# Four engine loops over batches 2 to 6, written out turn by turn

## The chip, the cores and the metric

One core of a Trainium2 chip. The metric is the device time of one execution in microseconds (us), of which the runs of a kernel give the median. The engines are TensorE (PE; PEld are its weight loads), VectorE (DVE), ScalarE (ACT), GpSimd (POOL) and SyncE (SP), which here issues all of the kernel's DMAs. Each engine has a sequencer that takes the engine's instructions in program order, does by itself the register, branch and semaphore instructions among them, and passes the others to the engine. Engines wait for one another through semaphores alone.

## What is computed

Two transformer-like layers on x of 8 batches x 256 tokens x 128 features, in float32:

```
# layer 0: causal attention with l2-normalised q and k, 16 heads of 64, one shared k and v
xn = ln(x, g_norm); q = xn @ Wq; k, v = split(xn @ Wkv)
k, v = with a null key and value (from cond) ahead of them
sim = l2norm(q) * q_scale @ (l2norm(k) * k_scale).T * 8 + bias_by_distance   # bias from a small network
y   = ln(softmax(causal, masked sim) @ v @ Wout, g_out)
# its mixture of experts: 8 experts of 256 hidden, top 2 of a router, and a shared expert
x   = x + sum_e w_e * ((y @ W1_e) * silu(y @ W3_e)) @ W2_e + shared(y)
# layer 1: a second mixture (8 experts of 64, top 2, leaky gates, a shared one), with logits from cond too
z   = moe1(x, cond)
x   = x + layernorm(z) * ln_g + ln_b       # the last block's attention has a capacity of 0 tokens here
```

## The kernel before

**Tiles and turns.** A batch has two tiles of 128 tokens; weights stay in SBUF (as high and low halves, so that three matmuls of one product give it in full precision, `split3`). Work is ordered by hand as a software pipeline over batches: turn b does the attention of batch b (`att`), the preparation of batch b+1 (`pre`: normalise, q, k, v), the first mixture of batch b-1 (`moe`), and the second mixture and the end of batch b-2 (`tail`). `parts(b)` (L94) says which of these four a turn has. There are ten turns, 0 to 9; turns 2 to 6 have all four, and `FULL` (L99) says so. Inside a turn, each engine goes through 16 steps, one per attention head h, and a list of conditions on h in its own `turn(b, has)` places the other parts' work between (PE L530, ACT L760, POOL L898, DVE L1229).

**Semaphores.** Every hand-over is a count that only grows. An engine waits for a count that is linear in b: `pe.wait_ge(p_ready, b * HEADS + h + 1)` and the like; `m_first(b)` (L111) and `d_use` (L123) give the counts of uses of the two shared PSUM banks `bank_m` and `bank_d`. On DVE a chain of small operations that read each other's results is linked by a semaphore of its own, step by step:

```
    def link(self, ins):                                             # L148
        self.k += 1
        ins.then_inc(self.sem, 1)
        self.eng.wait_ge(self.sem, self.b * self.per + self.k)       # L151
```

**The loops.** Turns 0 and 1 and turns 7 to 9 are written out: b is a number of Python's and every wait compares with a constant. Turns 2 to 6 are one loop in each of the four engines' programs (PE L658, ACT L847, POOL L953, DVE L1430): the turn's code stands once, b is a register, and the counts and the addresses that depend on the batch (`normalise_x` L1051, `take_mask` L1044, L1128) are computed from it by register operations ahead of the instructions that use them. At the end of a turn each engine adds one to its register and branches back, by itself; no barrier stands there. SP's program has no loop.

**Around a turn's edge.** The last work of a turn is expert 8's down product (PE `expert_down` L495, matmuls L501) and DVE's `add_expert` for it (L1184, acc, L1196). The next turn begins on PE with heads' transposes and scores, X1T (`tok_transposes` L464, L469: acc transposed into bank_d), values, and then LOG1 (`logits` L472, matmuls of `split3` L358 to L360 into bank_d), which reads yT_hi and yT_lo. Of these ACT writes yT_hi (`copy_hi` L752) and DVE yT_lo (`token_low` L1107, L1109). DVE's first work of a turn is `normalise_x` (L1054, xn), and `token_low` is its next. Three heads later PE does the output projection WO (`out_projection` L423, L427), whose result DVE normalises into yn (`output_stats` L1022, `output_scale` L1035, with the reciprocal root of L972 to L985); PE then transposes yn (L469). DVE's `normalise_values` (L1007: L1010, L1012) divides four heads' attention output into on; PE's `values` (L399, L410) of the next four heads waits for it, since it writes the same bank. POOL adds mask and bias for the next batch's heads (`mask_bias` L267, L270 and L271), squares q and scales it (L879, L887, L894).

Of the kernel before, what the change touches and what calls it, by code (L numbers as in the profile page):

```python
# [15 lines left out]
B, S, D = 8, 256, 128  # L16
# [77 lines left out]
def parts(b):  # L94

    return {"att": 0 <= b < B, "pre": b < B - 1, "moe": 1 <= b <= B, "tail": b >= 2}

FULL = {"att": True, "pre": True, "moe": True, "tail": True}  # L99
# [18 lines left out]
def m_use(name, b, has):  # L118

    return m_first(b) + m_order(has).index(name)  # L120
# [36 lines left out]
def build(nc, x_in, mask_in, split_in, down_in, rows_in, krows_in, cols_in, mats_in, sel_dram, rel_dram, out):  # L157
    with ExitStack() as ctx:
# [196 lines left out]
        def _(pe):  # L355
# [174 lines left out]
            def turn(b, has):  # L530
                att, pre, moe, tail = (has[n] for n in ("att", "pre", "moe", "tail"))
                m, m1 = b - 1, b - 2
                for h in range(HEADS):
                    if att and h == 0:
                        q_transposes(2, b, b, has)
                    ahead = h + LEAD
                    if att and ahead < HEADS:
                        scores(ahead, b, m_use(f"QP{ahead // 2}", b, has) if ahead % 2 == 0 else None)
                    if pre and ahead >= HEADS:
                        n = ahead - HEADS  # L540
                        scores(n, b + 1, m_use(("KT", "QP1")[n // 2], b, has) if n % 2 == 0 else None)
                    if moe and h == 2:
                        o_transposes(3, m, b, has)
                    if moe and h == 3:
                        out_projection(b, has)
                    if pre and h == 12:
                        k_transposes(b, has)
                    if isinstance(b, int) and b == 1 and h == 6:

                        pe.wait_ge(lo_split, PIECES)  # L550
                    if tail:
                        if h == 0:

                            tok_transposes("X1T", acc, None, m1)
                        if h == 1:
                            logits("LOG1", "wt", m1)
                        if h == 3:
                            weight_transposes(m1)
                    if pre and h == 1:
                        x_transposes(b, has)  # L560
                    if tail:
                        if h in (1, 2, 3):
                            gate_up(X0 + h - 1, m1)
                    if moe and h == 0:
                        values(HEADS - 1, m)
                    if moe and 6 < h < 6 + X0:
                        gate_up(h - 6, m)
                    if att:
                        p_transposes(h, b)
                    if moe and h == 6:  # L570
                        tok_transposes("YT", yn, yn_ready, m)
                    if att and h in PAIRS_AT:
                        q_transposes(PAIRS_AT[h], b, b, has)
                    if pre and h in FIRST_PAIRS_AT:
                        q_transposes(FIRST_PAIRS_AT[h], b + 1, b, has)
                    if tail:
                        if h in (3, 4):
                            weight_rows(h - 3, m1)
                        if h == 5:
                            layer1_down(m1)  # L580
                    if moe and 7 <= h < 7 + X0:
                        expert_down(h - 7, m)
                    if att and h == 1:
                        values(h - 1, b)
                    if pre and h in Q_AT:
                        q_round(Q_AT[h], b, has)
                    if pre and h == 6:
                        kv_round(b, has)
                    if att and h == 6:
                        values(h - 1, b)  # L590
                    if moe and h == 6:

                        logits("LOG0", "wr", m)
                        gate_up(0, m)
                    if att and h >= 1 and h not in (1, 6):
                        values(h - 1, b)
                    if att and h in (6, 10, 14):
                        o_transposes((h - 6) // 4, b, b, has)
# [50 lines left out]
            mm.then_inc(set_pe, 1)  # L649

            for b in (0, 1):
                if b == 1:

                    pe.wait_ge(set_dve, SET)
                    pe.wait_ge(sel_ready, 1)
                turn(b, parts(b))
            with pe.Fori(2, B - 1) as b:  # L658
                turn(b, FULL)
            for b in (B - 1, B, B + 1):  # L660
                turn(b, parts(b))

        @block.scalar
        def _(act):
# [95 lines left out]
            def turn(b, has):  # L760
                att, pre, moe, tail = (has[n] for n in ("att", "pre", "moe", "tail"))
                m, m1 = b - 1, b - 2
                for h in range(HEADS):
                    if att and h == 0:
                        copy_q(2, b, b, has)
                    if moe and h == 2:
                        copy_o(3, b, has)
                    if pre and h == 1:
                        copy_x(b, has)
                    if pre and h == 12:  # L770
                        copy_k(b, has)
                    if moe and h == 6:
                        copy_hi("YT", col("g_out"), m)
                    if moe and h == 7:
                        route_tanh(0, m)
                    if tail:
                        if h == 0:
                            copy_hi("X1T", 1.0, m1)
                        if h == 2:
                            route_tanh(1, m1)  # L780
                        if h == 3:
                            act.wait_ge(d_full, d_use("WT", m1) + 1)
                            nc.scalar.activation(wT_hi[:], bank_d[0:E, 0:S], ACT.Copy).then_inc(w_hi_ready, 1)
                        if h in (1, 2, 3):
                            gate_act(X0 + h - 1, m1)
                    if moe and 6 < h < 6 + X0:
                        gate_act(h - 6, m)
                    if att:
                        copy_pt(h, b)
                    if pre and 10 <= h < 10 + GROUPS:  # L790
                        q_high(h - 10, b)
                    if att and h in PAIRS_AT:
                        copy_q(PAIRS_AT[h], b, b, has)
                    if pre and h in FIRST_PAIRS_AT:
                        copy_q(FIRST_PAIRS_AT[h], b + 1, b, has)
                    if tail and h == 5:

                        act.wait_ge(d_full, d_use("DOWN", m1) + 1)
                        wait(act, out_stored, 16 * m1)
                        nc.scalar.activation(norm[:].rearrange("p t d -> p (t d)"), bank_d[:, 0:T * D],  # L800
                                             ACT.Copy).then_inc(d_free, 1)
                    if pre and h in Q_AT:
                        copy_q_round(Q_AT[h], b, has)
                    if pre and h == 6:
                        copy_kv(b, has)
                    if moe and h == 6:
                        gate_act(0, m)
                    if att and h in (6, 10, 14):
                        copy_o((h - 6) // 4, b, has)
                    ahead = h + LEAD  # L810
                    if att and ahead < HEADS:
                        exps(ahead, b)
                    if pre and ahead >= HEADS:
                        exps(ahead - HEADS, b + 1)
                    if piece_at(b, h) is not None:
                        split_hi(piece_at(b, h))
# [25 lines left out]
            q_high(3, -1)  # L842

            for b in (0, 1):
                turn(b, parts(b))
            with act.Fori(2, B - 1) as b:  # L847
                turn(b, FULL)
            for b in (B - 1, B, B + 1):
                turn(b, parts(b))  # L850

        @block.gpsimd
        def _(pool):
# [94 lines left out]
                    q_low(h // 2 + 1, -1)  # L948

            for b in (0, 1):
                turn(b, parts(b))
            with pool.Fori(2, B - 1) as b:  # L953
                turn(b, FULL)
            for b in (B - 1, B, B + 1):
                turn(b, parts(b))

        @block.vector
        def _(dve):
# [465 lines left out]
            V.tensor_copy(null_out[:], bank_u[:, 0:D]).then_inc(set_dve, 1)  # L1425

            for b in (0, 1):
                turn(b, parts(b))
            with dve.Fori(2, B - 1) as b:  # L1430
                turn(b, FULL)
            for b in (B - 1, B, B + 1):
                turn(b, parts(b))

# [49 lines left out]
```

## Time and profile before

| | us |
|---|---|
| median of 3 runs | 671.33 |
| lowest and highest run | 670.64, 674.66 |
| profiled execution, span from its first to its last instruction | 668.3 |

The profile is of one execution; the page gives its span and no other time, and what lies around the span shows as the distance of 3.0 us between it and the median. The page has the busy time of each engine, its course in 40 slices, DMA queues and the chain that ended last; further views answer by line, by stage and in order of time. In these views "issue" is idle time that ended with nothing the profile shows; L1430 is line 1430 of the kernel; a q behind an engine's name is its sequencer. Lengths of PE's matmuls are modelled at their ends, so distances between starts are the firmer numbers.

### The profile page before, as it was taken

The numbers are of one execution on the slowest core, as the hardware profiler recorded it, in microseconds if no ns is written. First come the engines' busy times: TensorE is split into PE (matmuls) and PEld (weight loads), VectorE is DVE, ScalarE is ACT, GpSimd is POOL, SyncE is SP. The second block draws the span as 40 slices with busy tenths as digits, with TensorE's granted clock in tenths as the row PEclk, the third lists the DMA queues.
The fourth block names the chain that finished last, engine by engine and source line by source line (L and its number), as shares of the span: only waits on it lengthen the run. The fifth ranks groups of instructions, "written<-read, shape, count | busy, mean of one in ns | idle before, by whom it ended". The sixth has DMA issues, their size and how long they took to land.

```text
span 668.3 us, 15072 instructions
## 1 busy us (share of the span) xinstructions
PE 589.3 (88%) x4580; PEld 558.0 (83%) x4580; DVE 489.5 (73%) x1937; ACT 348.8 (52%) x991; POOL 268.7 (40%) x383
## 2 busy tenths in 40 slices
PE   0747968889999999999999999998999999997974
PEld 0437868789999998999989989998999999996963
DVE  6598463388777977798678967897779867765863
ACT  1224766656755665556655675556556665531210
POOL 1247687725463454426351816263624500010010
PEclk9998977999999999999999999999989999997977
DMA  6080021000000000000000000000000000000000
GB/s 178 2 284 1 20 72 55 2 1 1 1 1 3 2 9 1 0 0 0 9 0 0 0 9 0 0 0 9 0 0 0 8 2 1 1 10 0 1 9 8
DMA packets 9066, 11.82 MB, mean 18 GB/s; under 512 B 664, under 2 KB 7080, under 8 KB 8880
## 3 DMA queue, kind: packets, MB, share of 16 engines
q1 hardware_dynamic: 9008, 11.19, 5.5%
q8 instruction: 19, 0.31, 0.2%
q14 instruction: 39, 0.32, 0.2%
HBM read 10.11 MB, written 1.07 MB: 17 GB/s over the span
## 4 chain that ended last, share of the span: by engine, by line
issue 34%; PE 30%; DVE 23%; POOL 7%; ACT 3%; DMA 2%; DVEq 1%; POOLq 0%; SPq 0%; ACTq 0%
PE bank_m L427 3%; DVE hid L1173 3%; PE bank_d L501 2%; DVE prob L1002 2%; DVE acc L1196 2%; POOL bias_b L270 2%; PE bank_pv L412 2%; PE bank_pv L411 2%; PE bank_s L386 1%; PE bank_pv L410 1%; PE bank_m L358 1%; PE bank_m L419 1%; PE bank_s L387 1%; PE bank_g L358 1%; PE bank_m L373 1%
## 5 line engine op out<-in xcount | busy, mean ns | idle before, releaser
L728 ACT ACTIVATE prob<-prob,s_min 128x129 f32<-128x129 f32 (+1 forms) x256 | 114.3, 449 | 85.8 <-DVE s_min L1002 85.8
L270 POOL TENSOR_TENSOR bias_b<-bias_all,mask_row 128x257 f32<-128x257 f32 x120 | 83.0, 692 | 62.4 <-DVE mask_row L1048 62.4
L1002 DVE CUSTOM_DVE_ANT_0 prob<-bank_s,bias_b 128x129 f32<-128x129 f32 (+1 forms) x256 | 81.2, 354 | 21.3 <-issue 18.1
L386 PE MATMUL bank_s<-kT_hi,qT 128*128 128x130 f32 (+1 forms) x256 | 78.9, 331 | 5.5 <-DVE kT_lo L1092 3.3
L501 PE MATMUL bank_d<-down,hid 128*128 128x128 f32 x576 | 76.7, 276 | 1.4 <-DVE acc L1196 1.1
L737 ACT ACTIVATE probT<-bank_pt 128x384 f32<-128x384 f32 x128 | 62.0, 484 | 26.3 <-PE bank_pt L397 25.8
L387 PE MATMUL bank_s<-kT_lo,qT 128*128 128x130 f32 (+1 forms) x256 | 74.4, 291 | 0.0
L501 PEld LDWEIGHTS bank_d<-down,hid 128*128 128x128 f32 x576 | 70.0, 192 | 3.0 <-DVE acc L1196 1.6
L887 POOL TENSOR_TENSOR q_raw<-q_raw,rn 128x512 f32<-128x512 f32 x32 | 33.6, 1050 | 94.6 <-DVE rn L985 94.6
L1173 DVE SCALAR_TENSOR_TENSOR hid<-act_g,bank_g 128x512 f32<-128x512 f32 x72 | 49.1, 682 | 26.9 <-ACT act_g L747 25.8
L1182 DVE TENSOR_TENSOR hid<-hid,bank_u 128x512 f32<-128x512 f32 x96 | 63.8, 665 | 3.3
L918 POOL TENSOR_TENSOR norm<-norm,krows 128x256 f32<-128x256 f32 x8 | 5.8, 727 | 144.0 <-DVE norm L1224 144.0
L358 PE MATMUL bank_g<-yT_hi,w_hi 128*128 128x256 f32 x184 | 58.5, 318 | 1.0 <-DVE hid L1173 0.5
L747 ACT ACTIVATE act_g<-bank_g 128x512 f32<-128x512 f32 x72 | 42.1, 584 | 32.2 <-PE bank_g L360 32.0
L386 PEld LDWEIGHTS bank_s<-kT_hi,qT 128*128 128x128 f32 x256 | 52.0, 203 | 7.7 <-DVE kT_lo L1092 3.1
L410 PE MATMUL bank_pv<-val,probT 128*128 128x64 f32 x256 | 45.6, 261 | 8.9 <-DVE on L1012 8.8
L410 PEld LDWEIGHTS bank_pv<-val,probT 128*128 128x128 f32 x256 | 41.4, 196 | 13.8 <-issue 10.8
L360 PE MATMUL bank_g<-yT_lo,w_hi 128*128 128x256 f32 x184 | 52.8, 287 | 0.0
L359 PE MATMUL bank_g<-yT_hi,w_lo 128*128 128x256 f32 x184 | 52.7, 287 | 0.0
L358 PE MATMUL bank_u<-yT_hi,w_hi 128*128 128x256 f32 x184 | 52.7, 287 | 0.0
L360 PE MATMUL bank_u<-yT_lo,w_hi 128*128 128x256 f32 x184 | 52.7, 286 | 0.0
L271 POOL TENSOR_TENSOR bias_b<-bias_all,mask_row 128x129 f32<-128x129 f32 x120 | 52.6, 439 | 0.0
(212 smaller groups left out, 1753.4 us busy)
## 6 DMA issues: line engine op xcount, KB each, us to landing
hid<-in_split SPq DMA_DIRECT2D x9, 295.0 KB, 2.8
bias_all<-bias_by_distance SPq DMA_DIRECT2D x4, 512.0 KB, 5.8
down<-in_down SPq DMA_DIRECT2D x1, 1984.0 KB, 11.3
out<-norm SPq DMA_DIRECT2D x8, 128.0 KB, 1.8
x_sb<-in_x SPq DMA_DIRECT2D x1, 896.0 KB, 9.9
bias_b<-in_split SPq DMA_DIRECT2D x1, 584.0 KB, 5.9
oT<-in_rows SPq DMA_DIRECT2D x1, 384.0 KB, 6.4
oT<-in_rows SPq DMA_DIRECT2D x1, 320.0 KB, 4.9
```

Source lines behind the costliest of these rows:

```text
L270: engine.tensor_tensor(bias_b[:, h, SB1:SB1 + S + 1], bias_all[:, h, :], mask_row[:, SB1:SB1 + S + 1], ALU.add)
L358: nc.tensor.matmul(dst, a_hi, b_hi, start=True, stop=False)
L360: return nc.tensor.matmul(dst, a_hi, b_lo, start=False, stop=True)
L386: nc.tensor.matmul(dst, q[:, t * P:(t + 1) * P], kT_hi[:, at:at + w], start=True, stop=False)
L387: mm = nc.tensor.matmul(dst, q[:, t * P:(t + 1) * P], kT_lo[:, at:at + w], start=False, stop=True)
L410: nc.tensor.matmul(out0, pt[:, 0:P], val[:, 0, :], start=True, stop=True)
L501: mm = nc.tensor.matmul(bank_d[:, t * D:(t + 1) * D], hid[:, h0:h0 + P], dn("w2", e * HC + c), start=(c == 0), stop=(c == HC - 1))
L728: i = nc.scalar.activation(p[:, at:at + w], p[:, at:at + w], ACT.Exp, scale=-1.0, bias=s_min[:, h % 4, t:t + 1], accum_out=s_sum[:, t, h:h ...
L737: nc.scalar.activation(probT[:, h % 2, :], bank_pt[:, 0:3 * P], ACT.Copy).then_inc(pt_copied, 1)
L1002: i = V.tensor_tensor_reduce(out=prob[:, h % 4, at:at + w], in0=bank_s[h % 2][:, at:at + w], in1=bias_b[:, h, at:at + w], scale=1.0, scala ...
L1173: i = V.scalar_tensor_tensor(out=h, in0=act_g[:, 0:w], scalar=1.0, in1=bank_g[:, 0:w], op0=ALU.add, op1=ALU.mult)
L1182: V.tensor_tensor(h, h, bank_u[:, 0:w], ALU.mult).then_inc(u_read, 1)
```

## The change

In each of the four engines' programs the split in three (turns 0 and 1, loop, turns 7 to 9) becomes one Python loop over all ten turns. The instructions that compute, move or store data stay the same, in the same order, on the same engines. For turns 2 to 6 b is now a number, so the waits compare with constants, columns are constants, and the loop's registers, branches and register operations are not issued. `parts(b)` gives for these turns what `FULL` gave. The engines' code for the five turns stands five times instead of once.

```diff
@@ PE, L652 @@
-            for b in (0, 1):
+            for b in range(B + 2):
                 if b == 1:
 
                     pe.wait_ge(set_dve, SET)
                     pe.wait_ge(sel_ready, 1)
-                turn(b, parts(b))
-            with pe.Fori(2, B - 1) as b:
-                turn(b, FULL)
-            for b in (B - 1, B, B + 1):
                 turn(b, parts(b))
@@ ACT, L845; the same on POOL (L951) and DVE (L1428) @@
-            for b in (0, 1):
-                turn(b, parts(b))
-            with act.Fori(2, B - 1) as b:
-                turn(b, FULL)
-            for b in (B - 1, B, B + 1):
+            for b in range(B + 2):
                 turn(b, parts(b))
```

## Rows read from the trace of the kernel before

**Rows 1.** The page: span, and part 1, busy time of each engine (share of the span).

```profile
span 668.3 us, 15072 instructions
...
PE 589.3 (88%) x4580; PEld 558.0 (83%) x4580; DVE 489.5 (73%) x1937; ACT 348.8 (52%) x991; POOL 268.7 (40%) x383
```

**Rows 2.** Busy time by stage, one turn of the loop: PE, PEld, DVE, ACT, POOL, PEclk, DMA.

```profile
249.00:320.00 71.00, 68.25 (x570) 65.68 (x569) 57.09 (x226) 42.31 (x123) 32.41 (x48) 1.00 0.01 2
```

**Rows 3.** By source line: loop headers and step links; times in ns.

```profile
L1430 DVEq COMPARE_BRANCH  x5: 60/68/68, 247.8 to 532.1; - x5
...
L847 ACTq COMPARE_BRANCH  x5: 40/45/45, 247.5 to 531.8; - x5
...
L658 PEldq COMPARE_BRANCH  x5: 83/220/247, 246.6 to 531.0; - x5
...
L151 DVEq ALU_OP  x210: 40/40/47, 184.9 to 523.6; - x105
```

**Rows 4.** Timeline of DVE, edges 1 to 2 and 2 to 3: start, length, operation, idle before.

```profile
178.15 0.62 DVE L1054 TENSOR_SCALAR xn<-x_sb,x_mv,x_rstd 128x128 f32 x2
179.91 0.42 DVE L1109 SCALAR_TENSOR_TENSOR yT_lo<-bank_d,yT_hi 128x256 fp32r<-128x256 f32 x1 [1.14 <-ACT yT_hi L754]
...
250.90 0.64 DVE L1054 TENSOR_SCALAR xn<-x_sb,x_mv,x_rstd 128x128 f32 x2 [2.74 <-issue]
```

**Rows 5.** Timeline of ACT, edge 2 to 3.

```profile
249.41 0.39 ACT L754 ACTIVATE yT_hi<-bank_d 128x256 fp32r<-128x256 f32 x1
```

**Rows 6.** Timeline of PE, edges 1 to 2, 2 to 3, 3 to 4, 5 to 6.

```profile
179.08 0.38 PE L469 MATMUL bank_d<-mats,acc 128*128 128x128 f32 x2
...
181.15 0.17 PE L358 MATMUL bank_d<-w_hi,yT_hi 128*128 128x8 f32 x1
...
189.43 2.84 PE L427 MATMUL bank_m<-down,oT 128*128 128x128 f32 x24
...
248.99 0.38 PE L469 MATMUL bank_d<-mats,acc 128*128 128x128 f32 x2
...
251.93 0.27 PE L358 MATMUL bank_d<-w_hi,yT_hi 128*128 128x8 f32 x1 [0.70 <-DVE yT_lo L1109]
...
260.31 2.95 PE L427 MATMUL bank_m<-down,oT 128*128 128x128 f32 x25
...
319.89 0.38 PE L469 MATMUL bank_d<-mats,acc 128*128 128x128 f32 x2
...
331.17 3.06 PE L427 MATMUL bank_m<-down,oT 128*128 128x128 f32 x26
...
461.56 0.39 PE L469 MATMUL bank_d<-mats,acc 128*128 128x128 f32 x2
...
473.11 3.06 PE L427 MATMUL bank_m<-down,oT 128*128 128x128 f32 x26
```

**Rows 7.** Timeline of DVE, small operations in turn 1 and in turn 3.

```profile
133.48 0.16 DVE L979 SCALAR_TENSOR_TENSOR y_rstd<-y_tmp,y_rstd 128x2 f32<-128x2 f32 x1
133.67 0.69 DVE L1069 TENSOR_REDUCE ss<-sq 128x8 f32<-128x512 f32 x1
...
136.06 0.97 DVE L984 SCALAR_TENSOR_TENSOR y_tmp<-y_tmp 128x2 f32<-128x2 f32 x1
...
304.57 0.65 DVE L977 TENSOR_TENSOR o_tmp<-o_rstd 128x2 f32<-128x2 f32 x1
...
310.19 0.16 DVE L985 SCALAR_TENSOR_TENSOR o_rstd<-o_tmp,o_rstd 128x2 f32<-128x2 f32 x1
310.39 0.20 DVE L1010 RECIPROCAL r_sum<-s_sum 128x8 f32<-128x8 f32 x1
```

**Rows 8.** Timeline of PE, the wait for on in turn 3.

```profile
311.47 0.41 PE L410 MATMUL bank_pv<-val,probT 128*128 128x64 f32 x2 [0.91 <-DVE on L1012]
```

**Rows 9.** Timeline of POOL in turn 3.

```profile
304.47 0.74 POOL L270 TENSOR_TENSOR bias_b<-bias_all,mask_row 128x257 f32<-128x257 f32 x1
```

**Rows 10.** Busy time by stage, a fall of the clock in turn 6 (columns of rows 2).

```profile
492.80:496.20 3.40, 3.40 (x19) 3.40 (x18) 2.41 (x14) 1.25 (x3) 1.48 (x4) 0.50 0.01 2
```

More of the change, by code:

```diff
@@ L948, in _ @@
                     q_low(h // 2 + 1, -1)
[L951 to L955, printed above, removed]
+            for b in range(B + 2):
                 turn(b, parts(b))
@@ L1425, in _ @@
             V.tensor_copy(null_out[:], bank_u[:, 0:D]).then_inc(set_dve, 1)
[L1428 to L1432, printed above, removed]
+            for b in range(B + 2):
                 turn(b, parts(b))
```

## The prediction

> **What bounds the kernel now.** I read the page first: TensorE (PE) is busy 589.3 of 668.3 us [rows 1]. Then the busy time by stage: a turn of the loop takes 71 us, in which PE is busy 68.25 with 570 matmuls, VectorE (DVE) 57.09, ScalarE (ACT) 42.31 and GpSimd (POOL) 32.41, at a granted clock of 1.00 [rows 2]. PE sets the length of a turn, so what can be won is time in which PE stands still, 2.75 us a turn. What the other engines save counts where it shortens such a wait.
>
> Third, the lines of the loop headers. The branch itself takes 68 ns on DVE, 45 on ACT and 220 on PE [rows 3]. On DVE something follows it. At the edge from turn 2 to turn 3, DVE's first operation (xn, L1054) starts at 250.90 after 2.74 us of idle time that ended with "issue", that is, with nothing the profile shows. At the edge from turn 1 to turn 2, where no branch is taken, the same operation starts at 178.15 with no idle time before it, and DVE then waits 1.14 us for ACT [rows 4]. The branch is taken four times (2 to 3, 3 to 4, 4 to 5, 5 to 6). I read the 2.74 us as the fetch of the loop's first instructions; that it follows a taken branch is in the rows, that it is a fetch is inference.
>
> Fourth, PE's own work around the edges. At the edge 2 to 3 PE waits 0.70 us before LOG1 (L358 into bank_d) for DVE's yT_lo (L1109); at the edge 1 to 2 it doesn't wait there [rows 6].
>
> **The change part by part.**
>
> *The taken branches.* Four go on each engine. Their price is read on PE, from X1T (L469, input acc) to the first matmul of WO (L427), between which the same matmuls stand in turns 2 to 6 [rows 6]:
> - 1 to 2, no branch taken: 189.43 - 179.08 = 10.35 us
> - 2 to 3: 260.31 - 248.99 = 11.32
> - 3 to 4: 331.17 - 319.89 = 11.28, and 4 to 5 likewise 11.28
> - 5 to 6: 473.11 - 461.56 = 11.55
>
> The excess is 0.97 + 0.93 + 0.93 + 1.20 = 4.03 us. From below it is bounded by the wait before LOG1 alone, 4 x 0.70 = 2.8 us; from above by DVE's whole idle time, 4 x 2.74 = 11.0, were PE to follow DVE one to one. I take 4.03, because the edge 1 to 2 is the same code without the branch. Most of the 2.74 us buys nothing, because ACT's yT_hi, which yT_lo needs, ends only at 249.41 + 0.39 = 249.80 [rows 5]. DVE can then write yT_lo by some 250.3, ahead of the 251.93 - 0.70 = 251.2 at which PE asks for it. PE is the last again, and DVE waits for ACT as it does at 1 to 2.
>
> On ACT, POOL and PE I cost the branch at nothing: the one wait of PE that the edge shows is that before LOG1, and its cause is on DVE. What hides PE's own branch are the matmuls queued in front of it; without that cover 4 x 0.22 = 0.9 us more would be won.
>
> *The register operations that compute the waits.* The links of DVE's step chains have 210 ALU_OP of 40 ns (L151) in five turns, 8.4 us [rows 3]. They run on the sequencer beside the engine's work. In the loop L1010 starts 310.39 - 310.19 = 0.20 us after L985, with such an operation between; in turn 1, in plain code, L1069 starts 133.67 - 133.48 = 0.19 us after L979 [rows 7]. So a link loses some 0.01 us, and 210 of them 2.1 us if each were on PE's path; from below it is zero, and a loss is excluded, since plain code has one instruction less at the same place. I take 0, the value of a link whose successor on PE isn't waiting, and keep 2.1 for the range. The waits stay: the same semaphores in the same order, compared with constants, and nothing new is queued behind them. The register operations of PE, ACT and POOL go with this answer.
>
> *More code to fetch.* Five turns are streamed instead of one. Bounds: zero, as in the loop's first pass and in turn 1, which are streamed now too and show no stop at the edge 1 to 2; or a stop of 2.74 us as after the branch [rows 4]. I take zero: straight code is the nearer case. No DMA of the kernel's own is moved; SyncE's stores wait on constants already.
>
> **Sum.** 668.3 - 4.03 = 664.3 us of span. The median of the runs shown, 671.33, lies 3.0 us above the span, which makes 667.3 us.
>
> At one place the Trainium skill speaks against this change. The rows have 68 ns for DVE's branch and 2.74 us of idle time behind it [rows 3, 4]. Advanced Engine Details and Errata, section Control Flow Timing, gives about 108 ns for a compare-and-branch and names nothing that follows; as an estimate from that page the four edges would cost 0.4 us and the sum be 670.9. The trace agrees on the branch itself and not on what follows it.
>
> **The rivals.**
>
> *A: nothing is won.* Either the edge costs PE no more than the branch itself, 4 x 0.07 = 0.3 us (671.1), or the 0.97 us moves to the next wait of PE in the same turn, the 0.91 us before L410 for DVE's on [rows 8] (671.3). For it: PE is busy 96% of a turn, and small waits of one kind often swap for another. Against it: from WO to WO turn 2 takes 260.31 - 189.43 = 70.88 us and turn 3 331.17 - 260.31 = 70.86 [rows 6], so the lead with which turn 2 came to WO wasn't given back behind it.
>
> *B: the wait for on shrinks too.* The 0.91 us [rows 8] ends a stretch in which DVE is never free, and in it DVE's smallest operations are stretched: L977 takes 0.65 us on 2 elements and ends at 305.22, just when POOL's L270 ends (304.47 + 0.74 = 305.21), where L985 takes 0.16 [rows 7, 9]. If POOL and DVE shift apart without their register operations, up to 5 x 0.91 = 4.6 us go: 662.7.
>
> *C: the same collisions get worse, and the kernel slower.* In turn 1, in plain code, L984 takes 0.97 us where 0.16 is undisturbed [rows 7]: 0.81 us lost in the chain to yn, for which PE waits next. One such hit more in each of the five turns costs 4.05 us and cancels the gain (671.4); two cost 8.1 and give 675.4. It decides from 0.81 us a turn. For it: the waits that order DVE against POOL are issued a little earlier or later than before. Against it: the two engines release each other by semaphores, so their order should repeat. The Trainium skill has a rule behind B and C (SBUF — State Buffer, section SBUF: two separate sides): DVE and GpSimd hold a shared pair of ports exclusively, each for its whole instruction. The two ends at 305.2 agree with it.
>
> *D: streaming stalls DVE.* If a fetch came late three times a turn and cost PE each time what a back-edge costs (0.97), 15 x 0.97 = 14.6 us come on top: 681.9. Against it: the edge 1 to 2.
>
> *The clock*, beside all of these: from 492.8 to 496.2 it was granted at 0.50, the lower level of 1.2 GHz, and 19 matmuls ran in 3.40 us where 570 x 3.40 / 71 = 27 run at the higher one [rows 2, 10]. That is 8 matmuls or 1.0 us, once in five turns. Turns that come earlier may have none or two such falls, 1.0 us to either side.
>
> **How the numbers follow.** The forecast has 0.70, at 667.3, and its own range goes from 664.2 (less 2.1 for the register operations and 1.0 for the clock) to 669.5 (only 2.8 won at the edges, and one more fall of the clock). A has 0.10, B 0.10, C 0.06, D 0.04. The range of 664.0 to 671.3 takes in A and leaves out B, D and most of C. A measurement of this kernel tells about 1% (6.7 us) from no change. Below 664.6 lie B and a corner of the forecast, 0.12; above 678.0 D and the tail of C, 0.05; between them 0.83.
>
> **What would show it.** Right: DVE's xn (L1054) starts without idle time behind acc (L1196) at each edge, yT_lo waits about 1.1 us for ACT's yT_hi, PE doesn't wait before LOG1, X1T to WO takes 10.35 us at every edge, and WO to WO some 69.9 us instead of 70.9; L151 has no ALU_OP left. Wrong: idle times of DVE of 2 us and more inside a turn that end with "issue" (D); edges of 10.35 us at an unchanged distance between two WOs, with the wait before L410 grown (A); that wait gone (B); the wait before L469 (input yn) grown, behind small DVE operations of 0.5 us and more (C).

## The result, and the profile after

The kernel after takes 661.31 us (median of 4 runs, 659.39 to 662.67) beside 671.34 before: ratio 0.984, 95% interval 0.981 to 0.987. The forecast of 667.3 was too high, and so was the lower end of its range, 664.0; the gain of 1.6% is more than the 1% that a measurement can tell. The profiled execution after is the longest of the four (662.67).

The page of after, span and busy times (as [rows 1]):

```profile
span 660.8 us, 13741 instructions
...
PE 587.4 (89%) x4580; PEld 557.9 (84%) x4580; DVE 485.6 (73%) x1937; ACT 349.3 (53%) x991; POOL 269.3 (41%) x383
```

1331 instructions are gone, and no matmul. Of the 7.5 us that the span lost PE's busy time has 1.9; the others are time in which it stood still. One turn (as [rows 2]):

```profile
247.17:316.00 68.83, 67.67 (x568) 65.49 (x567) 56.22 (x226) 42.25 (x123) 32.55 (x48) 1.00 0.01 3
```

The turn takes 68.83 us, with 1.16 in which PE isn't busy, where [rows 2] had 2.75. PE's timeline after, at the edges 1 to 2 and 2 to 3 (as [rows 6]), at yn, and at the wait for on (as [rows 8]):

```profile
178.19 0.38 PE L469 MATMUL bank_d<-mats,acc 128*128 128x128 f32 x2
...
247.18 0.38 PE L469 MATMUL bank_d<-mats,acc 128*128 128x128 f32 x2
...
249.25 0.17 PE L358 MATMUL bank_d<-w_hi,yT_hi 128*128 128x8 f32 x1
...
257.52 3.73 PE L427 MATMUL bank_m<-down,oT 128*128 128x128 f32 x32
...
273.67 0.38 PE L469 MATMUL bank_d<-mats,yn 128*128 128x128 f32 x2
...
307.66 0.41 PE L410 MATMUL bank_pv<-val,probT 128*128 128x64 f32 x2 [0.75 <-DVE on L1000]
```

The edge is as forecast: from X1T to WO 257.52 - 247.18 = 10.34 us (11.32 before), the wait of 0.70 ahead of LOG1 (L358) is gone, and every later edge has 10.34 too. On DVE (line numbers of after are 12 lower on DVE, 8 on POOL and 4 on ACT):

```profile
245.85 0.49 DVE L1184 SCALAR_TENSOR_TENSOR acc<-bank_d,acc 128x128 f32<-128x128 f32 x2 [0.17 <-PE bank_d L501]
246.26 0.81 DVE L1042 TENSOR_SCALAR xn<-x_sb,x_mv,x_rstd 128x128 f32<-128x128 f32 x2
248.01 0.42 DVE L1097 SCALAR_TENSOR_TENSOR yT_lo<-bank_d,yT_hi 128x256 fp32r<-128x256 f32 x1 [0.94 <-ACT yT_hi L750]
...
268.79 0.17 DVE L1020 TENSOR_SCALAR y_var<-y_mv 128x2 f32<-128x2 f32 x1
268.99 0.32 DVE L964 TENSOR_SCALAR y_rstd<-y_var 128x2 int32<-128x2 int32 x1
...
272.72 0.60 DVE L1026 TENSOR_SCALAR yn<-yn,y_mv,y_rstd 128x128 f32<-128x128 f32 x2
```

xn follows acc without the 2.74 us of [rows 4], and yT_lo waits for ACT, as at the edge 1 to 2 of before.

What wasn't forecast lies further on, between WO and the transposition of yn: 273.67 - 257.52 = 16.15 us after. In the kernel before it is 277.23 - 260.31 = 16.92, for in PE's timeline there stands

```profile
277.23 0.41 PE L469 MATMUL bank_d<-mats,yn 128*128 128x128 f32 x2 [0.60 <-DVE yn L1038]
```

and in all five turns of the loop it is 16.92 before and 16.15 after, 0.77 us less. Why yn came late is in DVE's timeline of before,

```profile
271.58 0.45 DVE L1032 TENSOR_SCALAR y_var<-y_mv 128x2 f32<-128x2 f32 x1
272.07 0.17 DVE L976 TENSOR_SCALAR y_rstd<-y_var 128x2 int32<-128x2 int32 x1
...
275.73 1.35 DVE L1038 TENSOR_SCALAR yn<-yn,y_mv,y_rstd 128x128 f32<-128x128 f32 x2
```

beside POOL's timeline of before,

```profile
268.90 1.04 POOL L879 TENSOR_TENSOR sq<-q_raw 128x512 f32<-128x512 f32 x1 [2.56 <-DVE ss L1069]
...
271.55 0.46 POOL L271 TENSOR_TENSOR bias_b<-bias_all,mask_row 128x129 f32<-128x129 f32 x1
275.96 1.04 POOL L879 TENSOR_TENSOR sq<-q_raw 128x512 f32<-128x512 f32 x1 [3.95 <-ACT q_raw L680]
```

and POOL's of after:

```profile
266.18 1.04 POOL L871 TENSOR_TENSOR sq<-q_raw 128x512 f32<-128x512 f32 x1 [3.04 <-DVE ss L1057]
...
268.83 0.46 POOL L271 TENSOR_TENSOR bias_b<-bias_all,mask_row 128x129 f32<-128x129 f32 x1
273.08 1.14 POOL L871 TENSOR_TENSOR sq<-q_raw 128x512 f32<-128x512 f32 x1 [3.80 <-ACT q_raw L676]
```

The pair of yn takes 1.35 us before and 0.60 after. Behind the "x2" stand two operations: in the records of before the second starts at 275.99, 31 ns behind POOL's square (275.96), and lasts 1.09 us, as long as the square and a little more. After, it starts 102 ns ahead of the square, lasts 0.34, and the square is stretched by 0.10 (1.14 for 1.04). So the square, where it is first, holds the operation up until it ends itself; where the operation is first, the square loses 0.10 of the 0.24 us in which the two overlap. The order at yn has turned round.

From WO of turn 2 to WO of turn 7 the sum is 352.10 us before and 342.67 after, 9.43 less: 4.07 at the four edges, 5 x 0.77 = 3.85 at yn, and 1.5 besides. Of these, 0.8 lie in turn 6, where the fall of the clock of [rows 10] is gone, and some 0.7 in the other four turns, in steps of under 0.1 us but for one: the wait for on is 0.16 shorter in turn 3 (0.91 to 0.75). In turns 2, 4, 5 and 6 that wait is 0.88 to 0.91 before and 0.91 to 0.93 after, so nothing is won there. Outside the five turns the execution after is 1.9 us longer; the clock falls in other places there.

### The profile page after: what moved, and what is told of

Read it like the earlier page. It is cut to its first block, busy times and chain, and to the rows that moved or that the text cites. A ratio compares the mean times of both kernels' runs of the same rounds, so it can differ in the third digit from the quotient of the medians.

```text
span 660.8 us, 13741 instructions
## 1 busy us (share of the span) xinstructions
PE 587.4 (89%) x4580; PEld 557.9 (84%) x4580; DVE 485.6 (73%) x1937; ACT 349.3 (53%) x991; POOL 269.3 (41%) x383
## 4 chain that ended last, share of the span: by engine, by line
PE 37%; issue 28%; DVE 24%; POOL 5%; ACT 4%; DMA 1%; DVEq 0%; POOLq 0%; SPq 0%; ACTq 0%
DVE hid L1161 4%; PE bank_m L427 3%; PE bank_d L501 2%; DVE prob L990 2%; DVE acc L1184 2%; PE bank_pv L411 2%; PE bank_pv L412 2%; PE bank_s L386 2%; PE bank_pv L410 2%; PE bank_m L373 2%; PE bank_s L387 2%; PE bank_d L526 2%; PE bank_m L358 2%; PE bank_g L358 1%; PE bank_m L360 1%
## 5 line engine op out<-in xcount | busy, mean ns | idle before, releaser
L270 POOL TENSOR_TENSOR bias_b<-bias_all,mask_row 128x257 f32<-128x257 f32 x120 | 83.3, 694 | 54.5 <-DVE mask_row L1036 54.5
L386 PE MATMUL bank_s<-kT_hi,qT 128*128 128x130 f32 (+1 forms) x256 | 77.1, 326 | 5.3 <-DVE kT_lo L1080 2.5
L358 PE MATMUL bank_g<-yT_hi,w_hi 128*128 128x256 f32 x184 | 59.1, 321 | 1.3 <-DVE hid L1161 0.9
L871 POOL TENSOR_TENSOR sq<-q_raw 128x512 f32<-128x512 f32 x32 | 33.9, 1060 | 48.8 <-ACT q_raw L676 33.9
L410 PE MATMUL bank_pv<-val,probT 128*128 128x64 f32 x256 | 45.2, 259 | 9.0 <-DVE on L1000 8.8
L271 POOL TENSOR_TENSOR bias_b<-bias_all,mask_row 128x129 f32<-128x129 f32 x120 | 52.8, 440 | 0.0
L358 PE MATMUL bank_u<-yT_hi,w_hi 128*128 128x256 f32 x184 | 52.8, 287 | 0.0
```

The costliest lines, as they stand in the source:

```text
L270: engine.tensor_tensor(bias_b[:, h, SB1:SB1 + S + 1], bias_all[:, h, :], mask_row[:, SB1:SB1 + S + 1], ALU.add)
L358: nc.tensor.matmul(dst, a_hi, b_hi, start=True, stop=False)
L386: nc.tensor.matmul(dst, q[:, t * P:(t + 1) * P], kT_hi[:, at:at + w], start=True, stop=False)
L410: nc.tensor.matmul(out0, pt[:, 0:P], val[:, 0, :], start=True, stop=True)
```

## The experiments

Two theories stood for the 0.77 us. T: a race between DVE's second yn operation and POOL's square, which turns at a threshold. R1: register operations cost engine time wherever they stand. (R2: an after-effect of the edge within the same turn.) The ratios below are to the kernel before, run beside each.

**One engine at a time.** From the kernel before, only DVE's loop is written out:

```diff
-            for b in (0, 1):
-                turn(b, parts(b))
-            with dve.Fori(2, B - 1) as b:
-                turn(b, FULL)
-            for b in (B - 1, B, B + 1):
+            for b in range(B + 2):
                 turn(b, parts(b))
```

> Only DVE's loop is written out; PE, ACT and POOL keep theirs. Theory T: the gain has two parts, 0.97 us at each of four edges, which is DVE's branch, and 0.77 us in each of five turns before L469 (input yn), where in the kernel before POOL's square (L879) started 0.03 us ahead of DVE's second yn operation (L1038) and held it up. T expects edges of 10.3 us from X1T to WO; DVE loses its register operations and comes some 0.08 us sooner to yn, so that it should just pass POOL: 663.5 us, or 667.3 if that margin isn't enough. Rival R1, all register operations of the sequencers cost PE a little everywhere: 667 to 668, with the turn shorter at many places by under 0.1 us. Rival R2, the wait before yn is an after-effect of DVE's late start of a turn: 661.5, the whole gain, from DVE alone.

Measured: 665.5 us, ratio 0.991 (0.987 to 0.994). All edges 10.36 us; yn unchanged, 16.92.

The reverse, PE, ACT and POOL written out as in that diff and DVE's loop kept:

> PE, ACT and POOL are written out, DVE keeps its loop. T: the edges keep their 11.3 us and DVE its idle time of 2.7 us after the branch, but POOL's wait has another form, POOL starts its square 0.065 us later than before, and DVE passes it: 671.3 - 3.8 = 667.5. R1: 671.3 less what PE, ACT and POOL save, some 669 to 670. R2: 671.3, nothing won.

Measured: 668.35 us, ratio 0.997 (0.994 to 0.999); one of the ten executions took 961.48 us and is not in the ratio. Edges 11.25 to 11.35, yn 16.83.

POOL alone written out:

> Only POOL's loop is written out. T: 667.5 if POOL's changed wait alone turns the order of L879 and L1038, with edges as before; 671.3 if it does not (the margin in the kernel before is 0.03 us, so either shows T's place, not its size). R1: 671.0. R2: 671.3.

Measured: 669.6 us, ratio 0.998 (0.995 to 1.000). Edges 11.3, yn 16.84.

PE, ACT and DVE written out, POOL's loop kept:

> PE, ACT and DVE are written out, POOL keeps its loop. T: edges of 10.3 us (4.0 us won), and yn as in the run with DVE alone: 663.5 if DVE's own 0.08 us is enough to pass POOL, else 667.3. R1: 661.5 to 662. R2: 661.5.

Measured: 665.61 us, ratio 0.992 (0.989 to 0.994). Edges 10.34, yn 16.91.

So the edge belongs to DVE's branch alone, and R2 falls: short edges leave yn at 16.9. That T expected DVE or the other engines alone to pass was a miss. Neither suffices.

**The two that suffice.** DVE's and POOL's loops written out, PE's and ACT's kept:

> Only VectorE's and GpSimd's loops written out; TensorE and ScalarE keep theirs. Theory T (the edge is VectorE's branch alone; the race at yn needs VectorE sooner and GpSimd's first operations later, and nothing else): edges 10.34 us, first yn product 16.15 us behind the WO load in turns 2 to 6, about 661.5 us, as fast as the kernel after. Rival R1 (register operations and waits of TensorE and ScalarE have a share): edges 10.34 us, but the turns between that of VectorE alone and that of the kernel after, about 664 us.

Measured: 661.73 us, ratio 0.986 (0.983 to 0.990): the kernel after again. PE's timeline, turn 3:

```profile
274.15 0.38 PE L469 MATMUL bank_d<-mats,yn 128*128 128x128 f32 x2
```

No wait stands there, edges are 10.36, yn 16.16. The register operations of PE and ACT cost nothing that shows, and R1 falls for these two.

```diff
             def square(k, b, has):
+                wait(pool, ss_ready, (b + 1) * QROUNDS + k - 1)
                 pool.wait_ge(m_free, m_use(name, b, has) + 1)
-                wait(pool, ss_ready, (b + 1) * QROUNDS + k - 1)
```

> All four engines written out, as in the kernel after, but GpSimd's squares wait first for ss_ready and then for m_free, so that the last wait is carried the other way round, as in the loop. Theory T (a race between VectorE's second yn operation and GpSimd's second square decides 0.77 us a turn; in the kernel after VectorE is about 0.10 us ahead of the square and passes, in the loops it is 0.03 us behind to 0.06 us ahead and is held for the length of the square): GpSimd's operation behind ss_ready starts about 0.07 us earlier again, it collides again with VectorE's y_var operation (0.45 instead of 0.17 us), VectorE arrives later at yn and is held there; from the turn's WO load to its first yn product 16.9 instead of 16.15 us in turns 2 to 6, edges unchanged at 10.34 us, about 665 us. Rival R1 (constants instead of registers are what pays, wherever the waits stand): no change, 16.15 us and 661.3 us.

Measured: 666.24 us, ratio 0.993 (0.991 to 0.996). No instruction was added, and half of the gain is gone. DVE's timeline,

```profile
274.76 1.40 DVE L1026 TENSOR_SCALAR yn<-yn,y_mv,y_rstd 128x128 f32<-128x128 f32 x2
```

and PE's:

```profile
276.31 0.41 PE L469 MATMUL bank_d<-mats,yn 128*128 128x128 f32 x2 [0.58 <-DVE yn L1026]
```

yn is at 16.90 in turns 2 to 6, y_var (0.47 us) meets L271 again, and the edges stay at 10.34.

Eight kernels together, turns 2 to 6, from the single records of the second yn operation and of the square, which the timeline merges (ahead: ns by which DVE's recorded start precedes POOL's; in the padded kernels further on the square holds the first yn operation, for 1.11 to 1.17 us, and yn is at 17.17):

| kernel | DVE ahead, ns | yn operation, us | WO to yn, us | WO 3 to WO 4, us |
|---|---|---|---|---|
| before | -37 to -30 | 1.08 to 1.09 | 16.92 | 70.86 |
| all but DVE out | 15 to 23 | 1.14 | 16.83 | 70.66 |
| after, waits swapped | 17 to 26 | 1.14 to 1.15 | 16.90 | 69.61 |
| POOL alone out | 20 to 28 | 1.14 to 1.15 | 16.84 | 70.79 |
| all but POOL out | 30 to 45 | 1.15 to 1.17 | 16.91 | 69.79 |
| DVE alone out | 54 to 59 | 1.18 | 16.92 | 69.92 |
| after | 95 to 104 | 0.34 | 16.15 | 68.83 |
| DVE and POOL out | 104 to 106 | 0.34 | 16.16 | 68.97 |

The recorded start isn't the grant: up to 59 ns ahead DVE is still held, from 95 it passes. POOL written out moves the balance by some 56 ns (DVE's 140 at y_var and y_rstd, less the 84 by which the square itself starts sooner), DVE by some 88 (no register operation ahead of L1069), and -31 + 56 + 88 = 113 is near the 95 to 104 of both. DVE's share stands in its timeline of before,

```profile
272.66 0.16 DVE L979 SCALAR_TENSOR_TENSOR y_rstd<-y_tmp,y_rstd 128x2 f32<-128x2 f32 x1
272.94 0.69 DVE L1069 TENSOR_REDUCE ss<-sq 128x8 f32<-128x512 f32 x1
```

as 0.28 us from L979 to L1069, where the same pair takes 0.20 after. So a few hundredths of a microsecond from two engines decide 0.77.

**The race taken away, with nothing written out.** The kernel before, with one wait more:

```diff
                     dst = sq[:, k % 2, 0:T * DH].rearrange("p (t d) -> p t d", t=T)
+                if k == 3 and has["moe"]:
+                    pool.wait_ge(yn_ready, b)
                 nc.gpsimd.tensor_tensor(dst, src, src, ALU.mult).then_inc(sq_ready, 1)
```

> The kernel before, all four loops kept, with one wait more on GpSimd: the square of round 3 also waits until yn is written, in every turn with an expert layer. Nothing is written out. Theory T: the square can no longer hold VectorE's second yn operation; the two yn operations take about 0.6 us together instead of 1.35, the first yn product comes 16.15 us behind the WO load in the turns, the edges stay at 11.3 us, about 5 x 0.77 = 3.8 us less than before, near 667 us. Rival R1 (register operations are what costs the 0.77 us): the first yn product stays at 16.9 us, near 671 us. Rival R3 (the square is on the path itself, and holding it back costs): slower than before.

Measured: 662.97 us, ratio 0.988 (0.983 to 0.993). POOL's timeline,

```profile
274.56 1.04 POOL L881 TENSOR_TENSOR sq<-q_raw 128x512 f32<-128x512 f32 x1 [4.47 <-DVE yn L1040]
```

and DVE's:

```profile
273.81 0.60 DVE L1040 TENSOR_SCALAR yn<-yn,y_mv,y_rstd 128x128 f32<-128x128 f32 x2
```

yn comes at 16.18 us in the loop, with all register operations in place, so R1 falls for DVE and POOL too. Turn 1 gains 1.3 us besides (12.93 for 14.23), since there the same square had held L984 (0.97 us in [rows 7]), and L270 behind it L985 (0.56). The edges stay at 11.3 to 11.55. The time is 4 us lower than T had it. Turns 2 to 6 and turn 1 account for 5.3 of 7.9 us, some 0.6 of this in turn 6, where the fall of the clock isn't there. Of the other 2.6, in the profiled executions, 1.4 lie behind turn 6, where the clock falls in other places; the rest I can't assign. Holding the square back costs nothing that shows, so R3 falls.

The same wait in the kernel after:

> The kernel after with the one wait of GpSimd's square of round 3 on yn, and nothing moved. Theory T: turns 2 to 6 stay as they are (16.15 us to the first yn product, 68.9 us a turn), since VectorE has won there already; in turn 1, where the loops' kernels and the kernel after both have 14.23 us, the square is held back too and the product comes at 12.93 us: 1.3 us less, 660.0 us. If the clock fall at 135 us that the kernel after shows in turn 1 goes as well, as in the two kernels with this wait so far, 2.8 us more, so 657.2 us.

Measured: 659.42 us, ratio 0.983 (0.980 to 0.986). Turns 2 to 6 as after (68.98), turn 1 63.91 instead of 68.09. The clock's fall in turn 1 did go; the busy time by stage of after,

```profile
135.10:141.90 6.80, 6.80 (x35) 6.80 (x34) 3.01 (x15) 1.83 (x4) 2.50 (x5) 0.50 0.00 0
106.80:117.00 10.20, 7.61 (x56) 6.51 (x57) 5.10 (x28) 8.52 (x27) 5.93 (x9) 1.00 0.20 59
```

and of this kernel:

```profile
135.10:141.90 6.80, 6.63 (x55) 6.25 (x55) 5.43 (x27) 3.69 (x10) 4.54 (x8) 1.00 0.00 0
106.80:117.00 10.20, 9.69 (x46) 9.50 (x47) 3.16 (x15) 7.95 (x26) 6.46 (x8) 0.50 0.22 60
```

But a longer fall stands earlier, at 106.8, and WO of turn 1 comes 3.7 us later (124.14 for 120.44). So at WO of turn 2 this execution is only 0.5 us ahead of that of after. The medians are 1.9 us apart; how much of this is the 1.3 of yn and how much the clock, these runs don't show.

**What stops DVE at the edge.** Long-satisfied waits inside two of the loops of before make their bodies longer (13 and 26 a head in a first kernel, 38 and 48 in a second):

```diff
@@ ACT, turn, each head @@
+                    if not isinstance(b, int):
+                        for _ in range(13):
+                            act.wait_ge(s_read, 1)
@@ POOL, batch_mask, each head @@
+                if not isinstance(b, int):
+                    for _ in range(26):
+                        pool.wait_ge(s_read, 1)
```

> The kernel before with waits that are long satisfied added inside two of its loops: 13 a head on ScalarE (215 to about 423 instructions a turn) and 26 a head on GpSimd (86 to about 500); VectorE has 397, TensorE 682. Nothing else is changed. Theory F (the stop behind a taken branch comes with the length of the loop's body, since the instructions of its beginning are no longer at hand): behind their branches ScalarE and GpSimd now stop for 2 to 3 us, where they took 0.26 and 0.29 us. Rival F2 (the stop is VectorE's own, or comes from what kind of instructions it has): 0.26 and 0.29 us as before. Both expect VectorE's stop of 2.7 to 3.0 us unchanged. The time itself says little here, since the added waits cost the two engines some us a turn.

Measured: 670.62 us, one run. Two waits share an instruction, so the bodies came to 312 (ACT) and 295 (POOL) instructions, short of DVE's 397; neither stopped, and this decided nothing. ACT's timeline:

```profile
318.41 0.19 ACT L728 ACTIVATION_READ_ACCUMULATOR prob<-prob,s_min 128x1 f32 x1
318.88 0.60 ACT L680 ACTIVATE qT<-bank_m 128x512 fp32r<-128x512 f32 x1 [0.28 <-PE bank_m L373]
```

> As the padded kernel before it, with more waits that are long satisfied: 38 a head on ScalarE and 48 a head on GpSimd. Two of them share one instruction, so that the turns come to about 215 + 16 x 19 = 520 instructions on ScalarE and 86 + 16 x 24 = 470 on GpSimd, both above VectorE's 397 (the first padding came to 312 and 295, and stopped neither). Theory F (the stop behind a taken branch comes with the length of the loop's body, from somewhere between 312 and 397 instructions): ScalarE and GpSimd stop 2 to 3 us behind their branches. Rival F2 (the length alone doesn't decide; TensorE's loop of 682 shows no stop either): 0.2 to 0.3 us as before. Both expect VectorE's stop of 2.7 to 3.0 us unchanged. The added waits make the turns longer by up to some us, so the time says little.

Measured: 703.64 us, one run, with 519 and 471 instructions; from X1T to WO PE now takes 15.9 to 16.0 us at the edges. ACT's timeline now,

```profile
329.66 0.19 ACT L728 ACTIVATION_READ_ACCUMULATOR prob<-prob,s_min 128x1 f32 x1
333.30 0.60 ACT L680 ACTIVATE qT<-bank_m 128x512 fp32r<-128x512 f32 x1 [3.45 <-issue]
```

and DVE's:

```profile
331.99 0.64 DVE L1060 TENSOR_SCALAR xn<-x_sb,x_mv,x_rstd 128x128 f32 x2 [2.74 <-issue]
```

From ACT's taken branch to its next instruction it is 2.61 to 2.75 us at all four edges (0.24 before), on POOL 2.65 to 2.91 (0.25 to 0.29 before), and 0.08 on ACT at the loop's end, where the branch isn't taken. F holds for these engines and F2 falls: the stop isn't DVE's own. The third part of the page, DMA queues, has the transfers: before,

```profile
q14 instruction: 39, 0.32, 0.2%
```

the first padded kernel,

```profile
q14 instruction: 41, 0.34, 0.2%
```

and the second:

```profile
q14 instruction: 93, 0.75, 0.3%
```

So the instructions are fetched anew behind a taken branch where the body is long. The single packets of before show it for DVE: one of 8192 bytes starts on this queue 0.94 to 1.22 us behind the end of each of the four taken branches, and none within 7 us behind the fifth, which isn't taken. PE's own queue (q8) moves nothing from 246 to 541 us in before. The bound lies between 312 and 397 instructions on DVE, ACT and POOL, if it is one bound for the three; PE's 682 show no stop. The Trainium skill (Runtime: NRT & Kernel Launch, section Instruction fetch mechanics) gives two pages of 256 instructions for most engines, 2048 instructions in all for PE, and a fetch before going on when a taken branch leaves the pages held. The trace agrees in kind: 519 is more than two pages, and PE's 682 fit. Whether 397 and 471 miss by where the pages' bounds lie, no run here shows. The Trainium skill has no time for the fetch in that section; here the stop is 2.6 to 3.1 us.

**The wait for on.** The prediction's rival B stood here. The kernel after, with one step of DVE moved one head later, behind the values' normalisation:

```diff
-                        if h == 12:
+                        if h == 13:
```

> The kernel after with one step of VectorE moved: the last steps of the reciprocal root for the next batch's keys stand one head later, behind the values' normalisation instead of ahead of it. Theory P (TensorE's wait for on ahead of the output product is on the path, 0.75 us a turn): the wait goes, and with it 5 to 6 times 0.75 us, so near 657 us. Rival (TensorE's next wait takes the place of the one removed, since VectorE's work is the same): 661 us, no change.

Measured: 660.01 us, ratio 0.984 (0.979 to 0.989), not told apart from after by the medians. The turns are 0.3 to 0.5 us shorter (68.51 for 68.83 in turn 3). PE's wait before L410 is gone, and its next one is

```profile
313.58 1.16 PE L501 MATMUL bank_d<-down,hid 128*128 128x128 f32 x8 [0.68 <-DVE acc L1184]
```

because the moved operations of two elements meet POOL's L270 and L271 again, DVE's timeline:

```profile
309.13 0.43 DVE L970 TENSOR_TENSOR o_tmp<-o_rstd 128x2 f32<-128x2 f32 x1
309.60 0.39 DVE L971 SCALAR_TENSOR_TENSOR o_tmp<-o_tmp,o_var 128x2 f32<-128x2 f32 x1
310.02 0.56 DVE L972 SCALAR_TENSOR_TENSOR o_tmp<-o_tmp 128x2 f32<-128x2 f32 x1
310.61 0.38 DVE L973 SCALAR_TENSOR_TENSOR o_rstd<-o_tmp,o_rstd 128x2 f32<-128x2 f32 x1
```

Waits of 0.75 to 0.93 us are gone, and new ones of 0.65 to 0.68 stand behind them: mostly the rival's answer, that PE's next wait takes over.

**Both edits**, in a kernel written out:

> All four engines written out, the keys' reciprocal root one head later and GpSimd's square of round 3 behind yn. If both theories hold this is as fast as the kernel after with the moved step alone, near 657 us, since the race at yn is already won in the kernel after; if the moved step lets GpSimd win that race again, the wait on yn is what keeps it, and this kernel is about 3.8 us faster than the one with the moved step alone.

Measured: 655.09 us (654.31 to 656.29), ratio 0.977 (0.972 to 0.982). It beats both kernels: its longest run is below the shortest of after. The turns are those of the moved step (68.54), turn 1 is 63.91. By the two kernels with one edit each (1.3 and 1.9 us below after) some 658 was to be had; its profiled execution comes to WO of turn 2 at 185.62 us (188.05 and 189.38 in theirs), with other falls of the clock. So 3 of the 6 us aren't the edits' for certain.

## Why the prediction was wrong

- **The edges: right.** 4.03 us were forecast, 4.07 came, on DVE's branch alone, and through the wait before LOG1. The fetch that was inferred is borne out by the padded kernels.
- **More code to fetch at nothing: right.** No turn of after has a stop. **A** didn't happen: the lead was kept to the next WO. **D** neither.
- **The register operations at 0: this step failed.** Their direct price on PE was indeed nothing that shows (DVE and POOL out is as fast as all out, and with one wait more the loop has yn at 16.18 us). But I argued "the same semaphores in the same order" and so no shift. The instruction that carries a wait changed on POOL, which freed y_var of L271, and DVE's chain lost 0.09 us at L1069; both together turned the order at yn: 3.85 us. The 0.01 us a link came from two different links, L985 to L1010 in the loop (0.20) and L979 to L1069 in plain code (0.19); L979 to L1069 takes 0.28 in the loop. With the 3.85 alone, 667.3 becomes 663.4; with the 0.7 in small steps and the 0.8 of turn 6, 662.0 beside 661.31 measured.
- **The 3.0 us from span to median** compare a faster execution's span with the median: in every run on record the time is 1.8 to 1.9 us above its own span. The forecast, 671.33 less 4.03, doesn't hang on it.
- **B had the mechanism and not the place.** The wait for on shrank in turn 3 alone, from 0.91 to 0.75 us; what went was the wait for yn, which the prediction named only as the place of C. The 1.35 us for two operations that take 0.60 could be read in the trace of before, one view away from [rows 7].
- **C's counter-argument was the other half of the error.** "Their order should repeat" doesn't hold: the two engines meet there without a semaphore between them, so engines do hold one another up by other ways than semaphores. In each kernel the order does repeat, in all five turns; between kernels it changes with hundredths of a microsecond. The Trainium skill (SBUF — State Buffer, section SBUF: two separate sides) has the one that starts first hold the pair of ports for its whole instruction; of VectorE's it names those in a two-port mode or with two SBUF inputs. The trace agrees on the length where POOL is first; behind DVE the square loses only 0.10 us, and the start that is recorded isn't what decides (59 ns ahead and held).
- The chance of 0.12 for faster by over 1% followed from B and a corner of the forecast alone having that size.

## What to carry to other kernels

Read a loop's edge on each engine separately, from the taken branch to the next operation, and price it by the wait of the bounding engine beside the same edge in plain code. Then look for operations of VectorE that last as long as a GpSimd operation beside them and end in a wait of the bounding engine: any edit that shifts either engine by 0.1 us may flip them, in either direction, and one semaphore that fixes the order gives the gain without the luck. When a flip is possible, widen the range on both sides by its price times the turns.

## What the runs showed of the hardware that was not expected

- A taken branch in a body of 397 to 519 instructions stops the engine for 2.6 to 3.1 us on DVE, ACT and POOL; on ACT and POOL with bodies of up to 312 the next instruction came 0.2 to 0.3 us behind it.
- A wait carried by GpSimd's operation started it 0.068 us behind the event, the same wait as an instruction of its own 0.133, and on a register operation ahead of it 0.148.
- Held by GpSimd's square, a DVE operation of 0.34 us took 1.08 to 1.18; where DVE passed, the square took 1.13 to 1.14 instead of 1.04. The loser pays, and GpSimd's loss cost nothing here.
- Where the clock falls to its lower level differs between kernels and, with the same turns, moves a start by up to 4 us (WO of turn 1 at 120.4 to 124.1).
